# First stage of a mixture-of-experts and attention kernel: four row buffers, low weight parts on TensorE and ScalarE, constants behind the statistics, an early gather

**Profiler page.** One profiled execution on the slowest core, in us unless ns is written; L12 is line 12 of the kernel. 1 busy time (PEld: TensorE's weight loads), 2 busy tenths in 40 slices (PEclk: granted clock), 3 DMA queues, 4 the chain that ended last, 5 costly groups with the idle time before them and its releaser, 6 DMA issues.

```text
span 842.4 us, 19975 instructions
## 1 busy us (share of the span) xinstructions
PE 682.6 (81%) x5658; PEld 610.6 (72%) x5690; DVE 539.0 (64%) x1808; ACT 470.8 (56%) x1702; POOL 355.1 (42%) x370
## 2 busy tenths in 40 slices
PE   2791299999992789999989999989751999999944
PEld 2791189999992667777777777868640999999933
DVE  5289956666663566667676766675754677777634
ACT  3681056666663266666666666666721566666633
POOL 5122554444434334444555555543533344444410
PEclk9999999999996799999999999999955999999968
DMA  9930033444444200001111111110114344443279
GB/s 303 280 103 0 9 110 126 130 128 132 126 113 138 57 26 26 27 26 40 51 52 52 51 53 51 45 35 24 46 57 126 108 126 126 134 127 122 94 269 330
DMA packets 58344, 83.82 MB, mean 100 GB/s; under 512 B 9616, under 2 KB 44307, under 8 KB 58260
## 3 DMA queue, kind: packets, MB, share of 16 engines
q1 hardware_dynamic: 45204, 48.03, 18.2%
q0 software_dynamic: 13056, 34.69, 13.0%
HBM read 45.90 MB, written 37.83 MB: 99 GB/s over the span
## 4 chain that ended last, share of the span: by engine, by line
issue 48%; PE 36%; DVE 6%; DMA 4%; SPq 2%; POOL 1%; ACT 1%; POOLq 0%; DVEq 0%; ACTq 0%
PE CC L1361 17%; PE A L1348 2%; PE SS L1378 2%; PE SS L1381 2%; PE SS L1380 2%; PE SS L1382 2%; PE SS L1379 2%; PE B L1348 2%; DMA h_rows<-h_store 2%; DVE shared L922 2%; DMA w_hi<-y_rows 1%; SPq L469 1%; PE F L1370 1%; DVE yg L922 1%; PE F L1369 1%
## 5 line engine op out<-in xcount | busy, mean ns | idle before, releaser
L601 POOL TENSOR_TENSOR pr<-pr,prec 128x1024 f32<-128x1024 f32 x31 | 58.7, 1893 | 130.1 <-DVE prec L1204 129.7
L585 POOL DMA_INDIRECT y_rows<-shared,y_dest x72 | 70.8, 983 | 90.4 <-DVE y_dest L1052 63.8
L572 POOL DMA_INDIRECT shared<-h_rows,tok_i x72 | 72.2, 1003 | 84.5 <-issue 58.1
L1361 PE MATMUL CC<-w_hi,rowsT_hi 128*128 x288 | 106.6, 370 | 0.2 <-DVE rowsT_lo L1040 0.2
L1361 PE MATMUL CC<-w_hi,rowsT_lo 128*128 x288 | 94.1, 327 | 0.0
L1361 PE MATMUL CC<-w_lo,rowsT_hi 128*128 x288 | 93.8, 326 | 0.0
L720 ACT ACTIVATE pr<-SS,nmax 128x128 f32<-128x128 f32 x256 | 90.3, 402 | 0.5 <-DVE nmax L1163 0.5
L644 ACT ACTIVATE shared<-CC 128x176 f32<-128x176 f32 x144 | 45.7, 317 | 73.9 <-PE CC L1361 71.0
L618 POOL DMA_INDIRECT h_regions<-h_store,dest x64 | 63.0, 984 | 42.5 <-DVE dest L1130 22.7
L1035 DVE TENSOR_TENSOR shared<-shared,CC 128x176 f32<-128x176 f32 x144 | 48.6, 338 | 50.0 <-ACT shared L644 33.6
L609 POOL DMA_INDIRECT yg<-y_rows,slot_i x64 | 62.2, 971 | 40.4 <-DMA y_rows<-shared 15.9
(11 more groups left out here) (283 smaller groups left out, 2005.8 us busy)
## 6 DMA issues: line engine op xcount, KB each, us to landing
shared<-h_regions SPq DMA_DIRECT2D x72, 129.0 KB
y_rows<-shared SPq DMA_DIRECT2D x72, 128.0 KB
w_lo<-y_rows SPq DMA_DIRECT2D x9, 512.0 KB, 7.8
x_sb<-in_x_dram SPq DMA_DIRECT2D x8, 512.0 KB, 8.4
out_dram<-x_sb SPq DMA_DIRECT2D x16, 256.0 KB, 4.9
w_hi<-y_rows SPq DMA_DIRECT2D x7, 512.0 KB, 12.9
w_lo<-in_gupT_dram SPq DMA_DIRECT2D x2, 1408.0 KB, 12.3
h_regions<-pad_rows SPq DMA_DIRECT2D x16, 129.0 KB
```

What stands on the lines that cost most here:

```text
L572: pool.indirect_dma_start(out=rows[:, s % RING, 0:D], out_offset=None, in_=h_dram[:, :], in_offset=bass.IndirectOffsetOnAxis(ap=tok_i[:, s ...
L585: pool.indirect_dma_start(out=y_dram[0:TOPK * TOKENS, :], out_offset=bass.IndirectOffsetOnAxis(ap=y_dest[:, RING * j + u:RING * j + u + 1] ...
L601: pool.tensor_tensor(pr[:, q, :, :], pr[:, q, :, :], prec[:, q, :].unsqueeze(2).to_broadcast([P, NH, P]), ALU.mult).then_inc(t["norm"], 1)
L1361: i = pe.matmul(CC[:, 512 * (u % 2):512 * (u % 2) + GU], rows_part[:, u % 2, c * P:(c + 1) * P], weights, start=(n == 1), stop=(n == 3 * DC))
```

**Timings so far.**

- time, median of 3 runs (lowest to highest): 839.68 us (837.69 to 842.67)
- the profiled execution: its own time, its span: 844.08 us, 842.4 us
- busy share of the span: PE, DVE, ACT, POOL: 81%, 64%, 56%, 42%
- granted TensorE clock, mean of the span; in the stage up to 106 us: 0.948; 1.00
- DVE busy in 46 to 69, 69 to 84, 84 to 97 us: 21.1 of 23, 14.1 of 15, 12.3 of 13 us
- PE busy in 69 to 84, 84 to 97 us: 1.0, 4.5 us
- two fp32 matmuls of 128 columns (L1284), start to start of the next work: 0.46 us
- one fp32r matmul of 352 columns (L1361), from start to start: 0.16 us
- fused attention weights on PE (L1254, L1258): 61.49 to 65.4 us
- 16 matmuls of the table (L1329): 1.12 us
- first matmul of the first experts (L1361) starts: 106.82 us

**Task.**

```python
def layernorm(x): ...                       # over the last axis, eps 1e-5
def ffn(x):                                 # E = 8 experts, H = 176, top 2, D = 256
    h = x.reshape(-1, D)                    # 4096 tokens
    probs = softmax(h @ router_w.T)
    vals, idx = top_k(probs, 2); vals /= vals.sum(-1)
    for e in range(8):
        gate, up = split(h @ gate_up[e].T)
        y = (silu(gate) * up) @ down[e].T
        acc += combine[:, e] * y
    return acc
def attn(x):                                # causal conv of 3 taps to q, k, v of width 64,
    ...                                     # 8 heads in blocks of 128, wo, projection to 256
x = x + 0.5 * ffn(layernorm(x))
x = x + attn(layernorm(x))
x = x + 0.5 * ffn(layernorm(x))             # the same FFN weights
```

**Patch.** Four buffers hold the normalised rows, one for each group (the new ones lie in `pr`, `yg` and `tile_oh`, which are used later), so normalisation waits for no store; VectorE waits for stores 2 and 3 before it writes into two of them. TensorE makes the low parts of experts 0 to 4 as identity times whole minus identity times high, and ScalarE writes them to `w_lo`; VectorE makes those of 5 to 7 behind the token table; GpSimd makes none. GpSimd's and VectorE's constants are made after the first statistics. One indirect gather is made early. The one-hots are compared with an fp16 iota, the list of experts is turned over TensorE, and ScalarE writes some products of the last sum to `shared` instead of in place.

```diff
 GpSimd
-            const_step(pool.memset(w_view[32:HBP, :, B_AT:B_AT + D], 0.0))
+            const_step(pool.memset(eps[:, :], EPS))
             const_step(pool.memset(ident[:, :], 0.0))
             const_step(pool.affine_select(out=ident[:, :], ...))
+            const_step(pool.memset(w_view[32:HBP, :, B_AT:B_AT + D], 0.0))
...
+            def warm_up():
+                pool.indirect_dma_start(out=shared[:, 2560:2560 + D], out_offset=None,
+                                        in_=x.rearrange("b s d -> (b s) d"),
+                                        in_offset=bass.IndirectOffsetOnAxis(ap=part_i[:, 0:1], axis=0)
+                                        ).then_inc(warm, 16)
+                pool.wait_ge(warm, 16)
...
-            correct_roots()
-            low_parts()
+            stats_of = list(enumerate(STATS))
+            correct_roots(stats_of[0:1])
+            other_constants()
+            correct_roots(stats_of[1:])
+            warm_up()
             gather_rows(0)
 ScalarE
-                    if g >= 2:
-                        a.wait_ge(first[f"stored{g % 2}"], 16 * (g // 2))
-                        a.wait_ge(first["transposed"], t - 2 * GROUP + 1)
-                    a.activation(h_rings[g % 2][:, t % GROUP, :], x_tile(t), ACT.Identity, ...)
+                    a.activation(h_rings[g][:, t % GROUP, :], x_tile(t), ACT.Identity, ...)
...
-                a.wait_ge(made, N_CONST)
+                a.wait_ge(made, 1)
...
-                for e in range(len(WEIGHTS_AFTER), E):
-                    weights(e)
+                def lows(e):
+                    for n, lo in enumerate(low_pieces(e)):      # 480, 480 and 256 columns
+                        at = e * LOW_PIECES + n
+                        a.wait_ge(low_pe, at + 1)
+                        a.activation(lo.bitcast(F32R), low_acc(at, lo), ACT.Copy).then_inc(low_act, 1)
+                lows(0)
+                weights(5)
+                lows(1)
+                weights(6)
+                weights(7)
+                a.wait_ge(loaded, 16 * len(loads))
+                attention_weights()
+                for e in range(2, PE_LOW):                      # PE_LOW = 5
+                    lows(e)
 VectorE
-                for c in range(len(STATS)):
+                for c in range(3):
+                    first_stats(c)
+                constants()
+                for c in range(3, len(STATS)):
                     first_stats(c)
...
-                        ins = v.tensor_scalar(lane_num(TOPK * b + k), iota_f[:, :], slane[:, b, k:k + 1],
+                        ins = v.tensor_scalar(lane_num(TOPK * b + k), iota_h[:, :], slane[:, b, k:k + 1],
...
-                                iota_f[:, 0:SLOT_TILES].unsqueeze(1).to_broadcast([P, n, SLOT_TILES]),
-                                stile[:, g * GROUP:(g + 1) * GROUP, :]...
+                                iota_h[:, 0:SLOT_TILES].unsqueeze(1).to_broadcast([P, n, SLOT_TILES]),
+                                stile_h[:, g * GROUP:(g + 1) * GROUP, :]...
...
                 first_places(2)
-                low_part(POOL_LOW)
+                v.wait_ge(first["stored2"], 16)
...
                 first_starts()
+                v.wait_ge(first["stored3"], 16)
                 for g in range(GROUPS - 1):
                     first_tiles(g)
...
-                for e in range(POOL_LOW + 1, E):
+                for e in range(PE_LOW, E):
                     low_part(e)
 TensorE
+            def low_parts(e):
+                pe.wait_ge(high, 2 * e + 2)
+                for n, (whole, hi) in enumerate(zip(low_pieces(e), high_pieces(e))):
+                    at, k = e * LOW_PIECES + n, whole.shape[0]
+                    after(pe, low_act, at - 1)
+                    pe.matmul(low_acc(at, whole), ident[0:k, 0:k], whole, start=True, stop=False)
+                    pe.matmul(low_acc(at, whole), minus_ident[0:k, 0:k], hi, start=False, stop=True
+                              ).then_inc(low_pe, 1)
...
-            pe.wait_ge(const, 4)
-            pe.wait_ge(made, N_CONST)
+            pe.wait_ge(made, 3)
             first_router()
-            pe.wait_ge(loaded, 16 * len(loads))
-            weights_vo()
+            pe.wait_ge(first["copied"], TILES + 2)
+            low_parts(0)
             first_ranks(GROUPS - 1)
             first_counts()
+            low_parts(1)
+            pe.wait_ge(loaded, 16 * len(loads))
+            weights_vo()
+            low_parts(2)
             bias_vo()
-            first_table()
-            pe.wait_ge(first["copied"], TILES + 2)
-            pe.wait_ge(low, 2 * E)
+            for g in range(GROUPS - 1):
+                first_table(g)
+            low_parts(3)
+            first_table(GROUPS - 1)
+            turn_experts()
+            low_parts(4)
+            pe.wait_ge(low_act, LOW_PIECES * PE_LOW)
+            pe.wait_ge(low, 2 * (E - PE_LOW))
```

More of the change, by code:

```diff
@@ L60 @@
 WEIGHTS_AFTER = {16: 0, 19: 1, 22: 2, 25: 3, 28: 4}
-POOL_LOW = 4
+PE_LOW = 5
+LOW_PIECES = 3
 EPS = 1e-5
@@ L141, in macaron_kernel @@
         ones_bf = sb("ones_bf", [P, P], BF16)
+        minus_ident = sb("minus_ident", [P, P], F32R)
+        iota_h = sb("iota_h", [P, P], F16)
         ident_bf = sb("ident_bf", [P, P], BF16)
@@ L177, in macaron_kernel @@
         stile = sb("stile", [P, TILES, TOPK])
+        stile_h = sb("stile_h", [P, TILES, TOPK], F16)
         slane = sb("slane", [P, TILES, TOPK])
@@ L180, in macaron_kernel @@
         starts = shared[:, 2048:2560].rearrange("p (i k e) -> p i k e", k=TOPK, e=E)
-        eidw = shared[0:1, 2880:2880 + SLOT_TILES * E].rearrange("p (i e) -> p i e", e=E)
+        passed_tile = sb("passed_tile", [SLOT_TILES, E - 1])
+        expert_at = sb("expert_at", [SLOT_TILES, 1])
         eidf = sb("eidf", [1, SLOT_TILES])
@@ L228, in macaron_kernel @@
         yg = sb("yg", [P, PAIRS, TOPK, D])
+        h_rings = [pr[:, :, :, :].rearrange("p b h s -> p (b h s)"), yg[:, :, :, :].rearrange("p q k d -> p (q k d)"),
+                   tile_oh[:, :, :].rearrange("p j n -> p (j n)").bitcast(F32)[:, 0:GROUP * D]]
+        h_rings = [h_ring, *(ring.rearrange("p (i d) -> p i d", d=D) for ring in h_rings)]
         lane_halves = shared[:, 0:2048], yg[:, :, :, :].rearrange("p q k d -> p (q k d)")
@@ L268, in macaron_kernel @@
         pool_steps = sem("pool_steps")
-        room = sem("room")
+        low_pe = sem("low_pe")
+        low_act = sem("low_act")
+        warm = sem("warm")
         w_in = [sem(f"w_in{k}") for k in range(2)]
@@ L277, in macaron_kernel @@
         low = sem("low")
-        first = {n: sem(f"first_{n}") for n in ("stats seed rstd normed transposed copied stored0 stored1 logits "
-                                             "picked ranked counted lanes tiles table tokens").split()}
+        first = {n: sem(f"first_{n}") for n in ("stats seed rstd normed transposed copied stored0 stored1 stored2 stored3 logits "
+                                             "picked ranked counted lanes tiles table tokens experts turned").split()}
         x_in = [sem(f"x_in{g}") for g in range(CHUNKS)]
@@ L283, in macaron_kernel @@
         for L in range(2):
-            for n in ("diff", "expd", "gate_pool", "weights_at", "g0", "g1", "g2", "g3", "rowsT", "rowsT_hi", "rowsT_lo", "gu", "silu",
+            for n in ("diff", "expd", "weights_at", "g0", "g1", "g2", "g3", "rowsT", "rowsT_hi", "rowsT_lo", "gu", "silu",
                       "hid", "hidT", "hidT_hi", "hidT_lo",
@@ L289, in macaron_kernel @@
         T = {n: sem(f"a_{n}") for n in (
-            "g0", "g1", "g2", "g3", "gate", "combined", "before", "after", "seed", "rstd", "normed", "xT",
+            "g0", "g1", "g2", "g3", "combined", "before", "after", "seed", "rstd", "normed", "xT",
             "xT_sb", "halo", "conv", "qk", "vhi", "qkv", "qkh", "qkh_sb", "vo", "vo_sb", "scores", "max", "exp", "rec",
@@ L305, in macaron_kernel @@
         ENGINES = 5
+        EXPERTS_AT = 512 + (TILES + 1) * E
         LOGITS = F, G, SS[:, 512:1024], F
@@ L333, in weight_parts, with low_pieces, high_pieces, low_acc @@
                 yield w_lo[0:rows_of, cols], w_hi[0:rows_of, cols], w_lo[0:rows_of, cols].bitcast(F32R)
+        def low_pieces(e):
+            half = B_AT // 2
+            for rows_of, at, width in ((P, 0, half), (P, half, half), (HB2, B_AT, D)):
+                yield w_lo[0:rows_of, e * EW + at:e * EW + at + width]
+        def high_pieces(e):
+            half = B_AT // 2
+            for rows_of, at, width in ((P, 0, half), (P, half, half), (HB2, B_AT, D)):
+                yield w_hi[0:rows_of, e * EW + at:e * EW + at + width]
+        def low_acc(at, like):
+            rows_of, width = like.shape
+            return (A, B)[at % 2][0:rows_of, 0:width]
         y_tokens = y_dram[0:TOPK * TOKENS, :].rearrange("(i p k) d -> p i (k d)", p=P, k=TOPK)
@@ L339, in y_pairs, with scaled_pair @@
             return held[:, n * 4 * D:(n + 1) * 4 * D].rearrange("p (i d) -> p i d", d=TOPK * D)
```

(114 more changed lines are left out.)

24 lines of the change are left out of this document (4 added, 20 removed).

**Outcome.** The kernel now needs 2.4% less time.

The changed kernel took 820.01 us (818.67 to 820.65) against 839.30 us (837.69 to 842.67): ratio 0.976, 95% interval 0.973 to 0.980. The median before now holds a fourth execution, so it differs a little from the one of three given ahead. The profiled execution took 820.22 us, span 818.5 us.

A forecast was written before the change was run, and what follows sets the result against it. The prediction took the serial lead-in before the experts as the bound, with TensorE becoming its limit: 15 us from the table's earlier end plus 2 from the gather, 17 us off 839.7, gives 823 us, 8 in 10 between 815 and 831.

The forecast's parts named there:

- The frame: Stage ahead of the experts: a serial lead-in, so the kernel gains what the experts' first matmul, at 106.8 us, gains.
- The router: Stage ahead of the one-hots: four buffers end ScalarE's 5.8 us wait, statistics go first; together 7.4 us earlier.
- GpSimd's constants would stand between its first two corrections: Router: first tiles start some 4 us sooner, but tile 4, at 17.45 us before, moves by about 2 us.
- One-hots of 200 to 260 ns: VectorE: 64 one-hot operations, 494 and 352 ns before, take 200 to 260 ns without GpSimd's low parts and with 16-bit input.
- The count at 65 us: VectorE: pick 2 released by the router at about 47.3 us, then some 17.7 us; count starts at 65, was 80.14.
- TensorE becomes the limit: TensorE after the count: 16.9 us, no shorter than before; the table ends near 82 us, 15 us earlier.
- The three low parts: TensorE after the count: three low weight parts at 2.7 us for an expert, 8.1 us.
- The fused weights: TensorE between count and table end: the fused attention weights take 3.9 us.
- the four table groups: TensorE, last in the chain after the count: the token table takes 4.5 us.
- The early gather: Behind the table: warmed up, the first gather, 5.14 us, loses its extra 4 us; VectorE's low parts let only 2 be won.
- The slower case: TensorE's pieces cost double, 29 us after the count, VectorE gains only the router's 7.4 us: 843 us; chance of slower 0.02.

**Why the prediction was right, and where it was not.**

The main cause of the 19.3 us (839.30 to 820.01) is that low weight parts no longer run on GpSimd beside VectorE's one-hots, nor on VectorE ahead of them. With the low parts alone put back the kernel took 828.16 us instead of 817.07 on the same chip, and the experts started 10.1 to 10.9 us later. The timeline of that run adds up: up to the count (the matmul that gives the tokens of each expert), the one-hots of groups 0, 1 and half of 2 took 2.5, 2.5 and 0.4 us more beside GpSimd's low parts, and VectorE's own low part 3.5 us, 8.9 us in all, and the count came 8.8 us later. Of these 3.5 us only some 1.4 are work: an expert's low part took 1.4 us on VectorE with no low part on GpSimd beside it. So, as an estimate, about 7.5 of the 8.9 us are what VectorE lost to GpSimd running beside it. The buffers come next: with two instead of four put back the experts started 6.2 to 7.0 us later, and the ratio to the kernel before was 0.982 instead of 0.976. Statistics ahead of the constants gave 1.5 to 2.3 us, and the early gather 0.4 at most, read in two single executions where VectorE's low parts ran ahead of the token table and not beside the gathers. Together that is 17.8 to 20.6 us, and the experts' first matmul moved from 106.82 to 86.84 or 87.63 us.

- **The frame, that the kernel gains what the experts' start gains,** held: 19.2 to 20.0 us there, 19.3 and 20.3 us in the medians. Forecast were 17 us and 823 us.
- **The router, 7.4 us earlier:** right. Tile 16's normalisation, which had waited for a store, moved from 36.69 to 28.84 us, and group 0's one-hots from 48.26 to 41.03 us, 7.2 us. That GpSimd's constants would stand between its first two corrections, and take half of the earlier start back, is what happened: the first tile came 4.2 us earlier, tile 4 only 1.95.
- **One-hots of 200 to 260 ns, once GpSimd is silent and the input 16-bit:** right, 229 ns. The gain is mostly the silence of GpSimd: with the low parts back on it, and fp16 input, 16 one-hots beside a low part took 6.12 us, and 3.65 us without. The fp16 iota gave only what lies between 261 ns (4.18 us for 16, before) and 229 ns.
- **The count at 65 us:** it came at 62.53. The step that failed is the wait: VectorE's choice of experts for group 2 ("pick 2") was to be "released by the router at about 47.3 us". The pick came at 44.66 us, as soon as group 0's one-hots, now 3.66 us instead of 6.67, were done. In the kernel before it had come at 54.85 us behind the one-hots too. I took VectorE's own work for a wait for the router, and so lost 2.6 us. From the pick to the count it was 17.9 us, forecast 17.7.
- **TensorE becomes the limit, 16.9 us from the count to the end of the table:** right as a limit (VectorE stood 1.64 us before it could read the table), 15.0 us in size. Its terms were off both ways. The three low parts took 10.3 us where the sum had 8.1: the first ran with the granted clock at 0.62 and took 4.4 us, the other two 3.2 and 2.7. The fused weights took 2.2 us for 3.9, and the four table groups 2.3 for 4.5 (a group's 16 matmuls are 0.69 us long instead of 1.12, and the next group starts after some 0.5 us). I had priced these from a TensorE that had stood waiting or had just left the router; behind the busy stretch they ran at about twice that rate, as 2.4 GHz against 1.2 would give. But the granted clock reads 1.00 for both kinds of rows, and 1.00 also from 54.3 to 59.9 us, where the pieces of another low part were 2.0 to 2.1 us apart; so these rows don't show the level.
- **The early gather makes the first gather short, worth 2 us:** wrong in cause. The first gather took 4.61 us, 5.14 before, and ended 1.0 us behind VectorE's low parts, which ran until 82.22 us (in the kernel before, 1.1 us behind them). With those low parts ahead of the token table it took 0.97 us, and 1.19 us without any early gather. It wasn't the first of its kind that was slow; VectorE held it up. From the table's end to the experts the change won 0.8 us, not 2. The Trainium skill, in SBUF — State Buffer, "SBUF: two separate sides", says that VectorE and GpSimd share a port pair as an exclusive lock, and that its loser waits for the whole instruction; a VectorE operation with two inputs in SBUF takes it against a GpSimd one that reads SBUF. The traces agree that the gather waits for VectorE: it ends 1.0 us behind the last low part and takes 0.97 us without them. But it waited for all six subtractions in a row, having started in the trace 0.7 us after the first, and not only for one instruction. That this lock is what held it is not shown: no run changed the kind of operation on VectorE.
- **The slower case** (low parts at double price for the whole chain on TensorE, and so 843 us) came true for the first low part behind the count alone: 4.4 us instead of 2.7, and 5.3 us in a second trace of the same kernel.

The count 2.5 us and the TensorE chain 1.9 us better than forecast, and the stretch behind the table 1.2 us worse, give some 3 us, the difference between 823 and 820.

Three things stay open. GpSimd's low parts and VectorE's own were not put back apart, so their shares (5.4 and 3.5 us up to the count) are read from a timeline and not from runs. The fp16 iota, the list of experts turned over TensorE and the new place of some products of the last sum were not put back either; the medians, 19.3 and 20.3 us, against 19.2 to 20.0 us at the experts' start leave about 1 us at most for all that lies behind it. And why the low rate shows at a granted clock of 1.00 isn't settled.

**What to carry to other kernels.**

Work that sits on an idle engine isn't free if that engine shares something with the limiting one: look for one instruction of the limiting engine whose time is bimodal (here 229 ns, and 382 on average beside a low part), and see which engine is busy in the slow half. A long first instruction isn't proof of a cold start; check when the neighbour's work ends before paying for a warm-up. When a chain is moved to an engine that waited before, price it from that engine's busy rows, and ask of each "wait" whether the waiting engine had work of its own up to that moment.

**What the runs showed of the hardware.**

- A GpSimd gather of 0.95 us takes 4.6 to 5.1 us when six fp32 subtractions run on VectorE beside it: its row starts 0.2 to 0.7 us after the first of them and ends 1.0 to 1.1 us after the last, as though it began only there.
- Both sides are slowed: 16 one-hots took 6.12 us beside GpSimd's two subtractions for one expert (3.65 alone), three tile one-hots 6.44 us (3.90 alone), and VectorE's own two subtractions 3.50 us (1.4 alone). GpSimd's two took 2.91 us beside the one-hots, 3.87 us beside VectorE's subtractions and 4.93 us beside the tile one-hots; no run has them with VectorE idle.
- fp16 input didn't speed up the tile one-hots, which read two tensors through broadcasts: 1,352 ns each, and a single one with fp32 input, with GpSimd idle, took 1,350 ns. The Trainium skill, in VectorE: DVE Perf Modes, "What auto-detection actually checks", wants every tensor to be 16-bit with a step of one for the mode that a two-tensor operation can reach; the repeated elements have a step of zero, and the trace agrees.
- The same 16 fp16 matmuls were 0.69 us long behind a busy TensorE and 1.12 us behind one that had waited 0.7 to 4.5 us, both at a granted clock of 1.00.
